# Attention and a routed feed-forward block on one core: one stream over the batches, fixed expert regions, and a unit table in two parts

### Which function is being tuned?

```python
x = L0_attn_X                          # (32, 256, 128) float32
xn = _layernorm(x, axis=-1)            # no weights, eps 1e-5
# attention, per batch of 256 rows, D_QUERY = 64
Q = xn @ Wq; K = xn @ Wk; V = xn @ Wv
scores = where(causal, Q @ K^T, -inf)
s = softmax(scores / sqrt(64), axis=2) @ V
# feed-forward with 8 experts, hidden size 512; each row has the expert of its largest logit
logits = xn.reshape(8192, 128) @ Wg + bg
one_hot = jax.nn.one_hot(jnp.argmax(logits, axis=-1), 8)
h = gelu(einsum('td,edh->eth', xn, W1)); y = einsum('eth,ehd->etd', h, W2)
ffn = einsum('etd,te->td', y, one_hot)
return x + s * silu(ffn)
```

### What was edited?

All of one batch's work, from the load to the send, is done in one pass of steps; each engine's program is a loop over steps `s`, fully unrolled, with each operation at a fixed lag. A ring of 16 batches of rows replaces the storage for all of X, and a row's normalised values are computed once, in place in the row that is sent. The expert is chosen for four batches at a time; a row's place is its expert's fixed region in device memory plus the number of earlier rows with that expert, which matrix products with a triangle and with ones accumulate. The buffer grows to 8 regions of 8,448 rows. The unit table has an early part (17 units from whole runs of 256 rows among the first 24 batches) and a rest (22 units), and units start at step 33, while the attention of the last batches is still running. Units without rows read a void unit. The split of W1 is done in 4 large pieces in place of 32. TensorE's banks for transposes, V, y, the transposed probabilities and attention are single where they were double.

```diff
+    REGION = TOKENS + UNIT
+    VOID_ROW = E * REGION
+    RB = 16
+    RG = 4
+    NR = B // RG
+    GT = RG * TB
+    EARLY_R = 6
+    EARLY = RG * EARLY_R * T // UNIT - (E - 1)
+    RC = 8
+    C0 = B + 1
+    LAST = max(C0 + UNITS + 5, B + 9)
...
+        T_BANK, V_BANK, Y_BANK, S_BANK, P_BANK, O_BANK, R_BANK = 0, 1, 2, (3, 4), 5, 6, 7
+        XS_BANK, UP_BANK, DOWN_BANK = (0, 1), ((2, 3), (4, 7)), (5, 6)
...
+            sp.wait_ge(early_rows, 1)
+            for b in range(RG * EARLY_R - RB, RG * EARLY_R):
+                sp.wait_ge(row_sent[b % RB], 32 * (b // RB + 1))
+            for k in range(EARLY):
+                if k == RC + 2:
+                    send_pads()
+                load_unit(k)
...
+            sp.wait_ge(rest_rows, 1)
+            for b in range(B - RB, B):
+                sp.wait_ge(row_sent[b % RB], 32 * (b // RB + 1))
...
+            for k in range(EARLY, UNITS):
+                load_unit(k)
...
+            for s in range(LAST):
+                if s + 3 < B and s % 2 == 1:
+                    rstd_of(ln_group_of[s + 3])
+                if 0 <= s - 7 < B:
+                    send(s - 7)
+                if 0 <= s - C0 - 4 < UNITS:
+                    send_out(s - C0 - 4)
...
+            for s in range(LAST):
+                if 0 <= s - 3 < B:
+                    softmax(s - 3)
+                if s < B:
+                    xnT_out(s)
+                if 0 <= s - 4 < B:
+                    probsT_out(s - 4)
+                if 0 <= s - 1 < B:
+                    v_out(s - 1)
+                    y_out(s - 1)
+                if 8 <= s < 8 + HC:
+                    sum_w1(s - 8)
+                if 16 <= s < 16 + HC:
+                    split_w1(s - 16)
+                if 0 <= s - C0 - 1 < UNITS:
+                    gelu(s - C0 - 1)
+                if 0 <= s - C0 - 2 < UNITS:
+                    tanh(s - C0 - 2)
...
+            for s in range(LAST):
+                if 0 <= s - 3 < B:
+                    mask_max(s - 3)
+                if 0 <= s - 5 < B:
+                    inverse(s - 5)
+                if s + 1 < B:
+                    normalise(s + 1)
+                if 0 <= s - 5 < B:
+                    att_out(s - 5)
+                if s + 4 < B:
+                    stats_of(s + 4)
+                if s >= RG + 1 and (s - RG - 1) % RG == 0 and (s - RG - 1) // RG < NR:
+                    choose((s - RG - 1) // RG)
+                if s >= RG + 2 and (s - RG - 2) % RG == 0 and (s - RG - 2) // RG < NR:
+                    place_rows((s - RG - 2) // RG)
+                if s + 4 < B:
+                    moments_of(s + 4)
+                if s == RG * EARLY_R + RG + 2:
+                    early_units()
+                if s == 13:
+                    scale_of_w1()
+                if 18 <= s < 18 + 3 * HC and (s - 18) % 3 == 0:
+                    split_w1((s - 18) // 3)
+                if 0 <= s - C0 < UNITS:
+                    split_hi(s - C0)
+                if 0 <= s - C0 - 3 < UNITS:
+                    gate(s - C0 - 3)
+                if 0 <= s - C0 < UNITS:
+                    split_lo(s - C0)
+                if 0 <= s - C0 - 3 < UNITS:
+                    combine(s - C0 - 3)
+                if s == B + 3:
+                    rest_units()
...
+                ranks = bank[R_BANK]
+                pe.matmul(ranks[:, 0:GT * E], below_h[:, :], chosen[:, r, 1:1 + GT, :].rearrange("p n e -> p (n e)"),
+                          start=True, stop=False)
+                for j in range(GT):
+                    last = pe.matmul(ranks[:, j * E:GT * E].rearrange("p (n e) -> p n e", e=E), ones_h[:, :],
+                                     chosen[:, r, j, None, :].broadcast_to([P, GT - j, E]),
+                                     start=False, stop=(j == GT - 1))
+                last.then_inc(ranks_done, 1)
...
+            for s in range(LAST):
+                if 0 <= s - 5 < B:
+                    att_of(s - 5)
+                if s < B:
+                    xnT_of(s)
+                if 0 <= s - 4 < B:
+                    probsT_of(s - 4)
+                if 0 <= s - 1 < B:
+                    v_of(s - 1)
+                    y_of(s - 1)
+                if 0 <= s - 2 < B:
+                    scores_of(s - 2)
+                if s == RG * EARLY_R + RG + 1:
+                    count_of(EARLY_R)
+                if s >= RG + 2 and (s - RG - 2) % RG == 0 and (s - RG - 2) // RG < NR:
+                    ranks_of((s - RG - 2) // RG)
+                if s == 12:
+                    sum_w1()
+                if s == B + 3:
+                    count_of(NR)
+                if 0 <= s - C0 < UNITS:
+                    load_expert(s - C0)
+                    xsT_of(s - C0)
+                if 0 <= s - C0 - 1 < UNITS:
+                    up(s - C0 - 1)
+                if 0 <= s - C0 - 2 < UNITS:
+                    down(s - C0 - 2)
```

More of the change, by code:

```diff
@@ L31 @@
 W_TOP = 16384.0
[L34 to L58, removed]
 def routed_block(nc, X, Wq, Wk, Wv, W1, W2, Wg, bg, out):
@@ L67, in routed_block @@
     TB = T // P
-    GROUP = 4
-    NG = NT // GROUP
     HC = H // P
[L71 to L74, removed]
     ROW = 3 * D + 1
-    VW = D + E
-    assert D == P and TB == 2 and H == 4 * P
+    PITCH = ROW + 1
+    VW = 1 + D + E
+    UNIT = 2 * P
+    UNITS = TOKENS // UNIT + E - 1
+    REGION = TOKENS + UNIT
[9 more added lines that the diff above has]
+    LAST = max(C0 + UNITS + 5, B + 9)
+    assert D == P and TB == 2 and H == 4 * P and B % RB == 0
+    ln_groups = [(0, 1), (1, 2)] + [(b, b + 2) for b in range(2, B, 2)]
+    ln_group_of = {b: g for g, (lo, hi) in enumerate(ln_groups) for b in range(lo, hi)}
     x_tiles = X.rearrange("b (h p) d -> p (b h) d", p=P)
@@ L123, in routed_block @@
[L123 to L153, removed]
@@ L187, in routed_block @@
         h_scale = sb("h_scale", [P, 1])
-        RB = 8
+        ident = sb("ident", [P, P])
+        mask = sb("mask", [P, 2 * P])
+        below = sb("below", [P, P])
+        below_h = sb("below_h", [P, P], F16)
+        ones_h = sb("ones_h", [P, P], F16)
+        neg_half = sb("neg_half", [P, 4])
+        first_key = sb("first_key", [P, E])
+        region_row = sb("region_row", [P, E])
+        region_part = sb("region_part", [P, E])
+        unit_no = sb("unit_no", [P, UNITS])
+        step_expert = sb("step_expert", [P, 2 * E])
@@ L190, in routed_block @@
+        zeros = sb("zeros", [P, 2 * E])
+        ids = sb("ids", [P, NT], I32)
+        pad_rows = sb("pad_rows", [P, 2, ROW])
+        rows = sb("rows", [P, RB * TB, PITCH])
+        stats = sb("stats", [P, NT, 6])
+        moments = sb("moments", [P, NT, 2])
+        var_eps = sb("var_eps", [P, NT])
+        rstd = sb("rstd", [P, NT])
+        xnT = sb("xnT", [P, 4, T])
+        v_ring = sb("v_ring", [P, 8 * TB, VW])
         y_sb = sb("y_sb", [P, 2, T])
-        masked = in_work(2, 3 * P)
-        neg_max = sb("neg_max", [P, 2, TB])
@@ L194, in routed_block @@
-        probs = xnT_ring[:, :, 0:3 * P]
-        inv_sum = sb("inv_sum", [P, 2, TB])
+        masked = sb("masked", [P, 2, 3 * P])
+        neg_max = sb("neg_max", [P, B, TB])
+        probs = sb("probs", [P, 2, 3 * P])
         probsT = sb("probsT", [P, 2, 3 * P])
[L198 to L212, removed]
+        inv_sum = sb("inv_sum", [P, B, TB])
@@ new lines, in routed_block @@
+        logits = sb("logits", [P, 2, GT, E])
+        best = sb("best", [P, 2, GT])
+        is_best = sb("is_best", [P, 2, GT, E])
+        key_best = sb("key_best", [P, 2, GT])
+        chosen = sb("chosen", [P, NR + 1, 1 + GT, E], F16)
+        place = sb("place", [P, 2, GT, E])
+        count_i = sb("count_i", [P, 2, E], I32)
+        full_i = sb("full_i", [P, 2, E], I32)
+        all_f = sb("all_f", [P, E])
+        pad_row_i = sb("pad_row_i", [P, E], I32)
+        n_units = sb("n_units", [P, 2 * E])
@@ new lines, in routed_block @@
+        upto = sb("upto", [P, 2, 2 * E])
+        before = sb("before", [P, 2, 2 * E])
+        rest_first = sb("rest_first", [P, E])
+        row_base = sb("row_base", [P, 2 * E + 1])
+        row_step = sb("row_step", [P, 2, 2 * E])
+        unit_ge = sb("unit_ge", [P, UNITS, 2 * E])
+        unit_ge_row = sb("unit_ge_row", [P, UNITS, 2 * E])
+        unit_ge_exp = sb("unit_ge_exp", [P, UNITS, 2 * E])
+        unit_shift = sb("unit_shift", [P, UNITS])
+        unit_row = sb("unit_row", [P, UNITS])
@@ new lines, in routed_block @@
+        unit_expert = sb("unit_expert", [P, UNITS])
+        unit_row_i = sb("unit_row_i", [P, UNITS], I32)
+        unit_expert_i = sb("unit_expert_i", [P, UNITS], I32)
+        tile_in = sb("tile_in", [P, RC, 2, ROW])
+        xs_hi = sb("xs_hi", [P, 2, UNIT], F16)
+        xs_lo = sb("xs_lo", [P, 2, UNIT], F16)
+        hidden = sb("hidden", [P, 2, HC, UNIT])
+        tanh_y = sb("tanh_y", [P, 2, 2 * D])
+        y_gate = sb("y_gate", [P, 2, 2 * D])
+        y_att = sb("y_att", [P, 2, 2 * D])
@@ L220, in routed_block @@
```

(271 more changed lines are left out.)

689 lines of the change are left out of this document (279 added, 410 removed).

### What does the profiler show before the change?

One profiled execution on the slowest core, in us unless ns is written; L12 is line 12 of the kernel. 1 busy time (PEld: TensorE's weight loads), 2 busy tenths in 40 slices (PEclk: granted clock), 3 DMA queues, 4 the chain that ended last, 5 costly groups with the idle time before them and its releaser, 6 DMA issues.

```text
span 296.3 us, 7762 instructions
## 1 busy us (share of the span) xinstructions
PE 237.0 (80%) x1858; PEld 219.7 (74%) x1859; DVE 199.1 (67%) x811; ACT 156.8 (53%) x354; POOL 175.7 (59%) x240
## 2 busy tenths in 40 slices
PE   0697787599999999710059999999999999999910
PEld 0496675599999989610039999999999999999910
DVE  3899989869999999684025665666566655666430
ACT  1378888458878787700015554555455545554500
POOL 6577820777777777777301655655565655565660
PEclk9999998779999999875559999999999999999995
DMA  4999531345666666644293355454554554542000
GB/s 128 273 249 353 153 97 47 126 148 189 215 201 212 200 213 213 204 165 155 109 300 127 101 143 169 139 184 139 176 167 141 151 178 134 168 153 92 2 0 0
DMA packets 40806, 46.76 MB, mean 158 GB/s; under 512 B 4667, under 2 KB 35263, under 8 KB 40784
## 3 DMA queue, kind: packets, MB, share of 16 engines
q1 hardware_dynamic: 33680, 28.10, 32.9%
q0 software_dynamic: 7104, 18.40, 17.3%
HBM read 28.10 MB, written 19.30 MB: 160 GB/s over the span
## 4 chain that ended last, share of the span: by engine, by line
PE 64%; DVE 12%; DMA 7%; issue 6%; POOL 5%; SPq 2%; DVEq 1%; POOLq 1%; ACT 0%
PE bank L908 23%; PE bank L892 6%; PE bank L893 6%; PE bank L894 6%; PE bank L813 4%; PE bank L823 4%; POOL sorted_rows L405 4%; DMA x_all<-in_L_attn_X_dram 3%; PE bank L835 3%; PE bank L870 3%; PE bank L852 3%; DVE stats L515 2%; PE bank L854 2%; PE bank L853 2%; PE bank L821 2%
## 5 line engine op out<-in xcount | busy, mean ns | idle before, releaser
L415 POOL DMA_INDIRECT out_dram<-xnT_all,out_ids x78 | 75.8, 972 | 68.5 <-issue 49.9
L494 ACT ACTIVATE xnT_all<-bank,h_scale 128x512 f32<-128x512 f32 x78 | 52.1, 687 | 45.8 <-PE bank L894 45.8
L908 PE MATMUL bank<-w_sb,xnT_all 128*128 x624 | 75.9, 275 | 0.0
L405 POOL DMA_INDIRECT sorted_rows<-x_all x64 | 62.6, 978 | 19.5 <-issue 11.3
L908 PEld LDWEIGHTS bank<-w_sb,xnT_all 128*128 128x128 f32 x624 | 72.7, 192 | 0.4
L721 DVE TENSOR_SCALAR xs_hi<-bank 128x256 f16<-128x256 f32 x39 | 16.6, 425 | 60.8 <-PE bank L870 60.8
L892 PE MATMUL bank<-xs_hi,w_hi 128*128 128x256 f16 x156 | 43.1, 276 | 0.0
L893 PE MATMUL bank<-xs_lo,w_hi 128*128 128x256 f16 x156 | 43.1, 276 | 0.0
L894 PE MATMUL bank<-xs_hi,w_lo 128*128 128x256 f16 x156 | 43.0, 275 | 0.0
L503 ACT ACTIVATE xnT_all<-bank 128x256 f32<-128x256 f32 x39 | 14.9, 383 | 43.8 <-PE bank L908 42.7
L870 PE MATMUL bank<-ident,x_all 128*128 128x128 f32 x78 | 15.5, 281 | 24.3 <-DMA x_all<-sorted_rows 24.3
(11 more groups left out here) (139 smaller groups left out, 482.8 us busy)
## 6 DMA issues: line engine op xcount, KB each, us to landing
x_all<-sorted_rows SPq DMA_DIRECT2D x39, 385.0 KB, 3.3
x_all<-in_L_attn_X_dram SPq DMA_DIRECT2D x16, 256.0 KB, 3.5
x_all<-in_L_attn_X_dram SPq DMA_DIRECT2D x32, 128.0 KB, 2.4
w_all<-in_L_ffn_W_dram SPq DMA_DIRECT2D x1, 2048.0 KB, 10.3
w_sb<-in_L_ffn_W_dram SPq DMA_DIRECT2D x4, 512.0 KB, 10.2
out_dram<-xnT_all,out_ids POOLq DMA_INDIRECT x78, 2.3
sorted_rows<-x_all POOLq DMA_INDIRECT x64
sorted_rows<-pad_row,pad_i POOLq DMA_INDIRECT x8, 3.0
```

The source lines that it names most:

```text
L405: pool.indirect_dma_start(out=buf[:, :], in_=r[:, 0:ROW], in_offset=None, out_offset=bass.IndirectOffsetOnAxis(ap=r[:, ROW:ROW + 1].bitcas ...
L415: pool.indirect_dma_start(out=out_rows, in_=tile_out[:, slot, h, :], in_offset=None, out_offset=bass.IndirectOffsetOnAxis(ap=out_ids[:, sl ...
L494: act.activation(hidden[:, s, 2 * q:2 * q + 2, :].rearrange("p c t -> p (c t)"), bank[2 * s + q][:, :], ACT.Gelu_apprx_tanh, scale=h_scale ...
L908: last = pe.matmul(bank[4 + s][:, h * D:(h + 1) * D], hidden[:, s, c, h * P:(h + 1) * P], w2_sb[c][:, bass.ds(own, D)], start=(c == 0), st ...
```

### How long did it take before?

| what | value |
|---|---|
| time, median of 3 runs | 298.63 us |
| span of the profiled execution | 296.3 us |
| TensorE busy | 237.0 us (80%) |
| VectorE busy | 199.1 us (67%) |
| ScalarE busy | 156.8 us (53%) |
| GpSimd busy | 175.7 us (59%) |
| DMA moved | 46.76 MB |

### Faster or slower?

Faster: a run takes 7.3% less time than it did.

The changed kernel takes 276.57 us (median of 4 runs, 276.01 to 277.83), against 298.63 us for the kernel before on the same chip: ratio 0.927, 95% interval 0.924 to 0.929, 22.1 us shorter. The prediction had 272 us, in a range of 260 to 287.

What follows compares the result with a forecast made beforehand. It took three engines near 100 us, waiting for each other in order, to bound the stream: 7 us start, 109 stream, 143 units, 5 leftover attention and second table, 6.3 tail, 2.3 from span to measured time: 272.6; predicted 272, range 260 to 287.

Steps and rivals of the forecast that it cites:

- the attention stage: Second stage of the kernel before, 60 to 128 us, where the prediction had TensorE busy 65.56 of 68.00 us.
- the 1.28 us: Estimated time with issue of each of GpSimd's 64 tile sends; with 17.1 us of powers, about 100 us of GpSimd.
- the hole of 21 us: TensorE idle while GpSimd sends the last rows and VectorE makes the unit table; said to close as units start early.
- 33 steps of the stream: Merged normalising and attention stream: 3.3 us a batch expected, 109 us in all, after an estimated 7 us of start.
- three engines near 100 us of work: In the stream, VectorE 98 us, TensorE about 106, GpSimd about 100, waiting for each other in order.
- dropping the second normalisation: In the merged stream, said to take 19.9 us of work off VectorE.
- 143 us for the units: Term of the sum: the 39 units with their fill, their work kept.
- 5 for the attention left over: Term of the sum: 5 us for attention work left of the last batches and the second table.
- 6.3 of tail: Term of the sum: tail as in the kernel before, from 290 us to the span's 296.3.
- The way to slower: Single PSUM banks and in-order waits stretch a step to 4.2 us, stream to 139, time to 302; chance of slower 0.04.

### Why was the prediction right, and where its reasons were not?

Right in direction and size (272 us forecast, 276.57 measured). The main causes, of about equal size: GpSimd's row sends start earlier, and units no longer wait for the last of them. In the kernel before, GpSimd sent pads and rows without a break from 51.9 to 144.2 us, and no unit could start before the last of them. The change starts the sends at 28.2 us, takes the eight pad sends off GpSimd, and lets up to 17 units start before the last rows are sent; six had begun when the last row send ended, at 132.9 us. With the units held back until all rows are sent and the table is complete, and the pad stores spread, the kernel took 283.27 us: 15.3 less than before, which is the merged stream. With the units let go early and the pad stores spread it took 266.73: 16.5 less again. The change as made gives 9.8 us of that back in a burst of pad stores.

Point by point:

- That TensorE is the busy engine of the attention stage and so its limit: wrong. The prediction read the highest busy share (65.56 of 68 us) as the limit. TensorE's last product started at 126.6 us while sends went on until 144.2. With 16 more sends at the front of that stage the old kernel took 21.2 us more, the whole of their 20.5 us. The Trainium skill, page "Perfetto Trace Analysis", section "What 'DMA-bound' means", lists an issuing engine whose track is solid DMA slices as a limit of its own, beside the transfer engines; here the trace agrees: 72 issues of 1.28 us without pauses, at a mean DMA share of only 0.61 from 60 to 128 us. The prediction had the 1.28 us as a load on GpSimd in the new stream, but not as the limit of the old stage.
- That the hole of 21 us, in which TensorE does nothing, closes: half right. TensorE no longer stops for 21 us, but it stops 8.4 us for the load of unit 10. The load queue had just spent 139.1 to 149.8 us on eight pad stores, which fill the unused rows of each expert's region; for each an address is read from a table and the store issued, about 1.5 us in all; the load then landed after 5.2 us. TensorE came back at a granted clock of 0.50 (1.2 GHz). With the stores issued one behind each unit load, the kernel took 266.7 us in place of 276.6. Another 2.8 us passed before the first unit, whose load waited for the sends of batch 23.
- That 33 steps of the stream take 109 us, 3.3 us each, from a start at 7 us: too much. The first transposes start at 7.9 us and step 33 at 108.3 us, so 33 steps took 100.4 us, 3.0 us each. The prediction let three engines near 100 us of work wait for each other. By its rows one of them sets the pace: GpSimd has no idle time above 0.3 us from 34 us to step 33, and the waits of the others for one another added little. No run took work off GpSimd in the new kernel, so that is read from the trace and not tested. VectorE has slack: with every tile normalised twice, 14.0 us more of VectorE work, the kernel took 4.9 us longer. So dropping the second normalisation explains at most a part of the stream's gain.
- That 143 us for the units, 5 for the attention left over and 6.3 of tail, 154.3 us, follow step 33: mis-sized. From 108.3 us to the span's end it took 166.6, that is 12.3 too much. With the pad stores spread it took 157.4, so the burst is 9.2 of it; the 2.8 of waiting for the first load are about the rest.
- The total was near by luck: the stream ended 7.7 us earlier than forecast (116 against 108.3 us), which hid most of the missing 12.3, and the range held.
- The way to slower, steps of 4.2 us because TensorE's result banks (PSUM) are single and engines wait in order: did not occur. With the single banks a step took 3.0 us.

What stays open: how the stream's 15.3 us divide among the earlier sends, the dropped second load and normalisation, and the smaller routing pieces. No run separated them. GpSimd's rows fit them best: the last row send starts at 143.3 us in the kernel before and at 126.6 with the units held back and the stores spread, 16.6 us earlier. There GpSimd begins to send at 29.3 us in place of 51.9, 22.5 us earlier, but then needs 98.3 us in place of 92.4. It has 10.2 us of pad sends less, and some 16 us of other work between the sends, mostly the powers for the normalisation, which the kernel before had done before its first send.

### What carries over to other kernels?

Look for the engine without pauses up to the end of a stage, not for the highest busy share: a DMA-issuing engine at 1.28 us a send can be that engine while TensorE looks like the limit. Look again after the change: here the same engine was without pauses in the new stream as well. When two phases are overlapped, ask of every queue what it does while the other phase starves: a burst of housekeeping stores belongs between loads, or where loads are far ahead. Hold one side of an overlap back in a run of its own; only so could the stream and the early start be priced.

### What did the runs show of the hardware that was not expected?

- In the burst a store whose address is read from a table cost the issuing queue about 1.5 us (eight in 139.1 to 149.8 us and the reads between), of which the issue itself was 0.37 to 0.40. With the first read, eight stores of 3.1 MB in all blocked the queue for 11.4 us (138.4 to 149.8), and the unit load behind them landed in 5.2 us against a median of 3.6. Unit loads, whose address is read from a table too, went out at 0.86 us each in the kernel before (eight in 6.42 us).
- 22 us of added instructions (64 of 0.343 us) raised VectorE's busy time by only 14.0 us, since neighbours overlap in the trace (two normalisations that start at 60.33 us take 0.67 us, and the next instruction starts at 60.85): the mean of one is not the price of one more.
